# Edge lists laid out in 126 rows of 169 columns instead of 128 rows of 167, in a four-layer graph network

### What is the reference?

```python
# layer 0: normalised adjacency
h = x @ W.T + b
deg = zeros(n).at[src].add(1.0); norm = deg[src]**-0.5 * deg[dst]**-0.5
out = segment_sum(norm[:, None] * h[dst], src)
# layer 1: two SAGE layers, mean over the neighbours
mean = segment_sum(h[src], dst) * deg_inv[:, None]
out = h @ W_self + mean @ W_neigh + b
# layer 2: attention over the edges, 4 heads of 64, and self loops
msg = xl[src] + xr[dst]
e = einsum('ehd,hd->eh', where(msg > 0, msg, 0.2 * msg), att)
p = exp(e - segment_max(e, dst)[dst]); alpha = p / segment_sum(p, dst)[dst]
out = segment_sum(alpha[..., None] * xl[src], dst) @ W_up
# layer 3: a sum over the edge types, then a gate
for r in range(8):
    u += segment_mean(x[src] where edge_type == r, dst) @ weight[r]
h = tanh(u) * z + x * (1 - z)
```

### Which lines change?

The edges lie in 126 rows of 169 columns, and the last row holds 125 edges. All loops over columns run 169 times, all tiles of edges have 126 partitions, and the loads of the edge lists move 125 full rows and one of 125 edges, where they moved 127 and one of 41.

```diff
-EP = 128
-ET = 167
-E_LAST = 41
+EP = 126
+ET = 169
+E_LAST = 125
```

### What does the profiler show before the change?

How to read it: one execution, slowest core, us unless ns; L and a number is a source line. 1 busy time by engine, 2 the same in 40 slices (tenths; PEclk the granted TensorE clock), 3 DMA queues, 4 the chain that set the end, 5 groups by cost and what they waited for, 6 DMA issues and landing times.

```text
span 3946.4 us, 55085 instructions
## 1 busy us (share of the span) xinstructions
PE 3524.5 (89%) x23089; PEld 3072.0 (78%) x23089; DVE 1780.8 (45%) x3913; ACT 851.1 (22%) x1277; POOL 1218.7 (31%) x947
## 2 busy tenths in 40 slices
PE   6980399999999688999997988999999999999988
PEld 5540279999999588887776956777888888888888
DVE  8840543223333443344344967664333333333476
ACT  0000122112001111111114942221222222222124
POOL 2778333223331167767774611000000000000021
PEclk7995599999999789999998999999999999999999
DMA  8478833773224234344434573422222222221132
GB/s 278 103 218 221 275 90 82 157 160 101 58 64 123 87 118 132 119 149 142 136 123 181 210 253 149 138 103 83 75 75 75 75 75 75 75 75 60 60 108 101
DMA packets 246822, 491.18 MB, mean 124 GB/s; under 512 B 83938, under 2 KB 133081, under 8 KB 244555
## 3 DMA queue, kind: packets, MB, share of 16 engines
q1 hardware_dynamic: 132054, 379.82, 28.6%
q0 software_dynamic: 74080, 52.74, 8.4%
q10 hardware_dynamic: 40438, 55.10, 4.0%
HBM read 318.18 MB, written 169.37 MB: 124 GB/s over the span
## 4 chain that ended last, share of the span: by engine, by line
PE 73%; DVE 7%; DMA 6%; POOL 5%; ACT 4%; issue 3%; SPq 0%; ACTq 0%; POOLq 0%; DVEq 0%
PE ps L350 41%; PE ps L656 18%; PE ps L543 3%; PE ps L544 3%; PE ps L545 3%; PE ps L416 2%; ACT pb L1724 2%; POOL T L1921 2%; DMA T<-cnt,adr 2%; DMA EM<-ee,adr 2%; POOL EM L1948 1%; PE ps L355 1%; POOL gr L1958 1%; POOL gl L1958 1%; DVE eqj L811 1%
## 5 line engine op out<-in xcount | busy, mean ns | idle before, releaser
L656 PE MATMUL ps<-mh,whl 128*128 128x384 f32 (+2 forms) x3072 | 670.0, 309 | 20.5 <-DVE gs L1288 14.4
L656 PEld LDWEIGHTS ps<-mh,whl 128*128 128x128 f32 x3072 | 518.1, 190 | 20.9 <-issue 14.5
L656 PE MATMUL ps<-ml,whl 128*128 128x384 f32 (+2 forms) x1536 | 472.5, 308 | 0.0
L350 PE MATMUL ps<-wb,xth 128*128 128x256 f32 (+1 forms) x2560 | 460.7, 282 | 7.1 <-DVE xtl L969 5.2
L1921 POOL DMA_INDIRECT TR<-cnt,adr x167 | 273.2, 1636 | 551.8 <-DMA TR<-cnt,adr 515.3
L350 PE MATMUL ps<-a,xh 128*128 128x384 f16 (+2 forms) x1600 | 426.4, 296 | 0.0
L350 PE MATMUL ps<-a,xo 128*128 128x384 f16 (+2 forms) x1600 | 424.7, 296 | 0.0
L1996 POOL TENSOR_TENSOR graw<-graw,rsb 128x1280 f32<-128x1280 f32 (+1 forms) x2 | 5.8, 2896 | 1326.8 <-DMA graw<-GD 1326.8
L350 PEld LDWEIGHTS ps<-wb,xth 128*128 128x128 f32 (+1 forms) x2560 | 389.2, 186 | 8.1 <-DVE xtl L969 5.4
L350 PE MATMUL ps<-wb,xtl 128*128 128x256 f32 (+1 forms) x1280 | 358.5, 280 | 0.0
L1341 DVE TENSOR_TENSOR tmp<-ps,ib 128x384 f32<-128x384 f32 (+2 forms) x256 | 123.8, 484 | 436.2 <-PE ps L656 311.8
(11 more groups left out here) (282 smaller groups left out, 6964.8 us busy)
## 6 DMA issues: line engine op xcount, KB each, us to landing
TR<-zero_w SPq DMA_DIRECT2D x80, 625.0 KB, 3.2
wraw<-in_L_gnn_weight SPq DMA_DIRECT2D x80, 512.0 KB, 3.4
EM<-neg SPq DMA_DIRECT2D x10, 2500.0 KB, 22.9
ar<-TR SPq DMA_DIRECT2D x72, 320.0 KB
eb<-EM SPq DMA_DIRECT2D x9, 2500.0 KB, 9.2
ar<-TR SPq DMA_DIRECT2D x72, 305.0 KB
slab<-T SPq DMA_DIRECT2D x27, 625.0 KB, 5.0
UD<-ue ACTq DMA_DIRECT2D x54, 256.0 KB, 3.0
```

What stands on the lines that cost most here:

```text
L350: i = pe.matmul(ap, l, r, start=(q == 0), stop=(q == len(pairs) - 1))
L656: ins = pe.matmul(ps[:, 0:cn], l, r, start=(q == 0), stop=(q == len(pairs) - 1))
```

### How fast was the old version?

| what | value |
|---|---|
| time, median of 3 runs | 3941.59 us (3938.82 to 3948.61) |
| the profiled execution's own time | 3948.2 us |
| its span | 3946.4 us |
| TensorE busy with matmuls | 3524.5 us, 89% |
| VectorE busy | 1780.8 us, 45% |
| GpSimd busy | 1218.7 us, 31% |
| mean granted TensorE clock | 0.942 of full speed |
| L1921, adds into the adjacency tables T | x167, mean 1559 ns |
| L1921, adds into the table TR | x167, mean 1636 ns |
| L1958, gathers into gl | x167, mean 1021 ns |
| L1948, writes of logits into EM | x167, mean 1098 ns |

### What was expected?

The prediction took GpSimd's chain of indirect transfers, in two stages, and the load of the edges to set the pace. Its terms, -7 + 3.7 + 3, came to near nothing: 3941 us, range 3929 to 3956.

### Did it help?

The kernel now needs 0.65% more time.

The kernel with 126 rows took 3969.4 us (median of 8 runs, 3964.4 to 3972.7) against 3943.2 us before (8 runs, 3938.1 to 3948.6): a ratio of 1.0065, 95% interval 1.0054 to 1.0076, some 26 us slower. The profiled executions took 3964.5 us (span 3962.7) against 3948.2 us (span 3946.4); the pair of profiles shows 16 us of the 26.

The account below looks back on a forecast made before the run.

Parts of the forecast that it names:

- The load of the edges: At the start: 125 rows and one load quicker than 127 and one, bringing the first add forward; gain of 7 us.
- Two more columns: Count tables: 3.7 us more; logits: 8.6 us more, of which 3 us remain after overlap; comparisons cancel.
- the longer transfers: Indirect transfers on GpSimd: no term in the sum; 5% growth appeared only in the way to the slower side.
- strongest way to the slower side: 140 paced adds and logits: uneven split over DMA engines, 5% per transfer, 13 and 25 us, about 3972 us.
- the 0.22 for slower: Whole kernel: chance given to a slower result, beside 0.56 for the same and 0.22 for faster.
- The overlap: Logits stage: last write lands near 2112 us, other branch at 2117.9, hiding 5 to 6 us of 8.6.

### Why was the prediction wrong?

**The main cause.** The kernel became slower because an indirect transfer of 126 rows costs GpSimd more than one of 128, and four of the five in each column lie in chains that the rest waits for. (The fifth, the add into the table by edge type, ends near 1244 us, and that table is first read near 2300 us.) With 169 columns but all transfers kept at 128 rows the kernel took 3945.0 us, as before (3944.4). With 126-row transfers and the gathers alone back at 128 rows it took 3957.6 us, and with all at 126 rows 3969.4 us. So the gathers account for about 12 us, and the other transfers, by subtraction, for about 12.6 us. The profiles of the first two of these kernels differ by 12.3 us at the start of the softmax: the adds into the adjacency tables end 4.2 us later and the logits' chain is 7.9 us longer.

**The load of the edges: right.** The prediction took 7 us from loading 125 rows and one in place of 127 and one. The first add into the tables started 7.9 us earlier, with the edge lists moving at up to 108 GB/s against 20 to 23.

**Two more columns: the sum was right, the terms were not measured one by one.** The prediction put them at 3.7 us in the tables and 3 us in the logits. With the quicker load, the two columns and 128-row transfers the kernel came out at 1.0003 of the time before (0.9992 to 1.0013), so these terms do cancel the load. In that kernel's profile the columns lengthened the chain of adds by 4.8 us and that of the logits by 4.7 us, where the prediction had 8.6 us before the overlap. Taken off the changed kernel, the two columns were worth 5.7 us, by four runs.

**The step that failed: the longer transfers got no term.** The sum took each of the 835 old transfers as unchanged, at nothing and without a reason. The gather's median went from 963 to 1018 ns and from 947 to 997 ns (5 to 6%), the write of logits from 1017 to 1032 ns (1.5%), the add from 1557 to 1576 ns (1.2%). In the stage of the logits GpSimd is busy or issuing most of the time, and in the two profiles with 169 columns the chain took 717.9 us with 128 rows and 737.2 us with 126: 19.3 us. In the tables the last add started at 399.9 us with 128 rows and at 401.2 to 404.1 us with 126, up to 4.2 us later. In all, the term that was missing measures 24.4 us (3969.4 against 3945.0).

The prediction had this as its strongest way to the slower side: 126 rows split unevenly over the DMA engines, 5% on each transfer, 13 us in the adds and 25 us in the logits, 3972 us. That this is near 3969.4 us is in part luck. Its two terms on top of 3941 us give 3979 us, and the adds grew by 1.2% and not by 5%, so that their part came to at most some 4 us and not 13; the 5% held for the gathers alone. The split is not uneven either, as far as the packets show: they fit 9 rows on each of 14 engines, and two engines without rows. The mistake was the weight: this way got a share of the 0.22 for slower, although the thought that rows are dealt out over the engines by a divisor had just been used for the load of the edges. It has two faces here: 125 rows load quicker than 127, and an indirect transfer of 126 rows is slower than one of 128.

**The overlap: right in this profile, but not a constant.** The prediction let the other branch of that stage, the products for the last layer, hide 5 to 6 us. In the profiles of the kernel before and after, it hid 6.5 us: the last write of logits started 23.0 us later and the softmax 16.5 us later. But the last product was sent at 2115.9 us before, at 2118.7 us after, and at 2107.3 us in the kernel with 169 columns and 128-row transfers, where nothing was left to hide. A slack read from one execution should have had a range; why the products move is not shown.

**What stays open.** The two profiled executions differ by 16.3 us and the medians by 26. The profile of the changed kernel was among the quickest of its runs, that of the kernel before among the slowest of its own. In the latter the softmax waited for late products until 2118.05 us; had it waited for the logits alone, which by the same time to land were there near 2111.5 us, that execution would have been some 6.5 us shorter, by my estimate. This may be a large part of the other 10 us, but no single profile shows it. In the first stage the last add started at 401.2 us in the changed kernel's profile, but at 404.1 us with the gathers put back and at 403.7 us with 126 rows of 167 columns. Some of the rest may lie there. It is also not shown how GpSimd spends the added time; only that it comes with row counts that 16 does not divide, and with packets of 8 bytes. For the adds and writes, 19 and 15 ns on each instruction make about 6 us of their 12.6 us; the rest, among it longer means of the gathers beside them and later landings, was not taken apart.

### What carries over to other kernels?

Choose the partition count of an indirect transfer so that 16 divides it, before counting columns: padding 126 rows up to 128 (3945.0 us) was cheaper than leaving two rows out (3969.4 us). The layout that loads the data may differ from the one that is transferred: 125 loaded rows and 128 transferred rows kept both quick, though here the two more columns used up the gain. When one engine issues hundreds of small instructions back to back, 50 ns on each is worth more than a column or two (some 12 us for the gathers here). A slack between two branches that is read from one execution can be gone in the next.

### What did the runs show of the hardware?

- GpSimd's time for an indirect gather of 1 KB rows was 0.94 us for 112 rows, 0.95 us for 128, 0.98 us for 120, 1.00 us for 126 and 1.21 us for 125; for an add of 4-byte elements, in the order 112, 128, 120, 126, 125, it was 1.50, 1.56, 1.59, 1.58 and 1.97 us.
- An add left as many packets of 4 bytes in the records as it had rows, and 16 more. Added to these were packets of 8 bytes with no data of the kernel: none for 128 and 112 rows, 8 for 120, 18 for 126, 275 for 125.
- Serial writes of logits also followed each other more slowly: at the end of the stage the last two started 2.87 us apart with 128 rows (2106.40 to 2109.27 us) and 2.98 us apart with 126 (2129.34 to 2132.32 us).
